# Causal attention: the last normalisation moved from DVE to ACT for three of four batches

**Profiler page.** The page is one execution under the profiler, slowest core; times in us unless marked ns, Lnnn a source line. Parts: engine busy times, 40 slices in busy tenths (PEclk is TensorE's granted clock), DMA queues, the critical chain, the costliest instruction groups (busy, mean ns, idle before and its releaser), DMA issues. The chain is left out here.

```text
span 1700.6 us, 25283 instructions
## 1 busy us (share of the span) xinstructions
PE 1367.4 (80%) x8729; PEld 945.9 (56%) x8729; DVE 1111.8 (65%) x2389; ACT 800.3 (47%) x1380; POOL 513.4 (30%) x571
## 2 busy tenths in 40 slices
PE   2887889649897999955788888888888887549997
PEld 1465555338785888944454455445545442337776
DVE  3679879743355576445878866886687760366786
ACT  3355553324453333220256655665566666355552
POOL 1331706315113455410112112121112221125664
PEclk7888968759997999965689999998999997678999
DMA  4000000209640000069234324432534100100001
GB/s 148 0 1 0 1 1 1 62 1 202 124 109 0 1 0 1 1 158 124 27 115 61 39 39 125 52 45 33 136 40 64 14 3 1 39 13 1 25 25 50
DMA packets 80659, 80.07 MB, mean 47 GB/s; under 512 B 51377, under 2 KB 66529, under 8 KB 77473
## 3 DMA queue, kind: packets, MB, share of 16 engines
q1 hardware_dynamic: 62560, 70.25, 20.4%
q10 hardware_dynamic: 16800, 7.67, 2.3%
q0 software_dynamic: 1184, 0.70, 0.7%
HBM read 56.43 MB, written 20.97 MB: 46 GB/s over the span
## 5 line engine op out<-in xcount | busy, mean ns | idle before, releaser
L1992 ACT ACTIVATE shared<-banks 128x512 f32<-128x512 f32 x576 | 313.2, 597 | 244.5 <-PE banks L1806 237.8
L2112 DVE TENSOR_REDUCE d_top<-banks 128x1 f32<-128x512 f32 (+3 forms) x512 | 275.3, 583 | 95.9 <-PE banks L1839 79.9
L2207 POOL TENSOR_SCALAR_AFFINE_SELECT shared<-shared 128x256 f32<-128x256 f32 (+1 forms) x320 | 115.4, 361 | 561.1 <-ACT shared L1992 553.6
L1806 PE MATMUL banks<-d_queries,d_keys 54*128 54x512 f32 (+3 forms) x768 | 153.5, 438 | 51.7 <-ACT shared L1992 44.8
L1825 PE MATMUL banks<-d_keys,d_queries 52*128 52x512 f32 (+3 forms) x768 | 153.6, 439 | 44.9 <-DMA d_queries<-d_scratch 13.6
L1855 PE MATMUL banks<-shared,d_value 128*17 128x512 f32 (+3 forms) x1536 | 170.7, 537 | 15.7 <-POOL shared L2207 13.3
L1806 PEld LDWEIGHTS banks<-d_queries,d_keys 54*128 54x128 f32 x768 | 69.2, 197 | 198.5 <-ACT shared L1992 155.1
L1825 PEld LDWEIGHTS banks<-d_keys,d_queries 52*128 52x128 f32 x768 | 74.0, 211 | 87.8 <-DVE d_top L2112 31.4
L2112 DVE TENSOR_REDUCE d_top_late<-banks 128x1 f32<-128x256 f32 (+3 forms) x256 | 112.1, 481 | 16.0 <-PE banks L1839 16.0
L1380 POOL TENSOR_TENSOR b_h_lo<-b_act_ring,b_h_hi 128x512 fp32r<-128x512 f32 x64 | 84.5, 1329 | 87.0 <-DVE b_h_hi L1363 87.0
L2540 POOL TENSOR_TENSOR shared<-shared 128x512 f32<-128x512 f32 x64 | 85.3, 1357 | 77.9 <-ACT shared L2419 77.7
(11 more groups left out here) (360 smaller groups left out, 3428.0 us busy)
## 6 DMA issues: line engine op xcount, KB each, us to landing
d_keys<-d_scratch SPq DMA_DIRECT2D x93, 128.0 KB, 6.7
d_queries<-d_scratch SPq DMA_DIRECT2D x93, 128.0 KB, 8.7
d_scratch<-d_part_hi SPq DMA_DIRECT2D x32, 256.0 KB, 2.1
d_scratch<-d_part_lo SPq DMA_DIRECT2D x32, 256.0 KB, 2.1
shared<-in_L_ffn_fc_B_dram SPq DMA_DIRECT2D x23, 256.0 KB, 3.7
c_raw_a<-in_L_ffn_fc_A_dram SPq DMA_DIRECT2D x20, 256.0 KB, 3.6
x<-in_L_attn_x_dram SPq DMA_DIRECT2D x4, 1024.0 KB, 8.4
out_dram<-x SPq DMA_DIRECT2D x8, 512.0 KB, 2.9
```

The lines of the kernel that those rows point to most:

```text
L1806: last = pe.matmul(banks[:, S_BANK + (first + slot) % BANKS, off:off + G - at], keys[rows, quad, p, kt * P:(kt + 1) * P], queries[rows, qu ...
L1992: act.activation(prob[:, n % PROBS, h, :], banks[:, S_BANK + i % BANKS, :], ACT.Exp)\
L2112: dve.tensor_reduce(out, banks[:, MAX_BANK + (HEADS * n + h) % max_ring(unit), off * P:(off + width) * P], AX_X, ALU.max, negate=True)\
L2207: pool.affine_select(out=tri, in_=tri, pattern=pattern, compare_op=ALU.is_ge, fill=0.0, base=0, channel_multiplier=-1).then_inc(s_causal, 1)
```

**Starting point.**

- time, median of 3 runs (lowest, highest): 1709.1 us (1700.24, 1710.6)
- profiled execution: its time, its span: 1702.31 us, 1700.6 us
- mean granted TensorE clock: 0.876
- busy: PE, DVE, ACT, POOL: 80%, 65%, 47%, 30% of the span
- L2158, the eight tiles of four batches: x32, median 406 ns each
- exponentials, L1992: x576, 313.2 us busy
- row maxima, L2112: 275.3 and 112.1 us busy in two groups

**Reference program.**

```python
def _layernorm(x, axis=-1, eps=1e-05):
    m = jnp.mean(x, axis=axis, keepdims=True)
    v = jnp.var(x, axis=axis, keepdims=True)
    return (x - m) / jnp.sqrt(v + eps)
...
def _L1_attn_ref(x, Wq, Wk, Wv, Wo):
    ...
    q = (x @ Wq.T).reshape(b, s, H, HD).transpose(0, 2, 1, 3)
    k = (x @ Wk.T).reshape(b, s, H, HD).transpose(0, 2, 1, 3)
    v = (x @ Wv.T).reshape(b, s, H, HD).transpose(0, 2, 1, 3)
    scores = jnp.einsum('bhqd,bhkd->bhqk', q, k) / jnp.sqrt(jnp.float32(HD))
    ...
    attn = jax.nn.softmax(scores, axis=-1)
    out = jnp.einsum('bhqk,bhkd->bhqd', attn, v)
    out = out.transpose(0, 2, 1, 3).reshape(b, s, d)
    return out @ Wo.T
...
x = x + _layernorm(_L1_attn_ref(_layernorm(x, axis=-1), L1_attn_Wq, ...), axis=-1)
```

**Modification.** In quad 0 of batches 1, 2 and 3, DVE no longer makes the normalised tiles of the batch before. After the reciprocal it computes one more small tensor, shift = -mean * rstd (128x8), and ACT makes the tiles as Identity(y * rstd + shift), four after its exponentials of step 4 and four after those of step 5. The last batch is settled on DVE as it was.

```diff
@@ attention_causal, buffers and semaphores
+        shift2 = sb("d_shift2", [P, BT]), semaphore s_shift2
@@ ACT, attend, after the exponentials of step n
                         if n == 4:
                             mixed_out(b, quad, 0)
                         if n == 3 and settled is not None:
                             settle(settled)
+                        if n in (4, 5) and settled is not None:
+                            output_normed(settled, range(4 * (n - 4), 4 * (n - 4) + 4))
...
+                def output_normed(b, tiles):
+                    act.wait_ge(s_shift2, b + 1)
+                    for t in tiles:
+                        act.activation(y[:, t, :], y[:, t, :], ACT.Identity, bias=shift2[:, t:t + 1],
+                                       scale=rstd2[:, t:t + 1]).then_inc(s_yn, 1)
@@ DVE, attend, ahead of the maxima of step n
                         if settled is not None and n in (4, 5):
                             if n == 4:
                                 output_inverse(settled)
-                            output_normed(range(4 * (n - 4), 4 * (n - 4) + 4))
+                                dve.scalar_tensor_tensor(shift2[:], moments2[:, :, 0], -1.0, rstd2[:], ALU.mult, ALU.mult)\
+                                   .then_inc(s_shift2, 1)
```

More of the change, by code:

```diff
@@ L1548, in attention_causal @@
         stats2, moments2 = sb("d_stats2", [P, BT, 6]), sb("d_moments2", [P, BT, 2])
-        std2, rstd2 = sb("d_std2", [P, BT]), sb("d_rstd2", [P, BT])
+        std2, rstd2, shift2 = sb("d_std2", [P, BT]), sb("d_rstd2", [P, BT]), sb("d_shift2", [P, BT])
         raw = prob[:, 1].rearrange("p h n -> p (h n)").rearrange("p (m a e) -> p m a e", m=4, a=KT)
@@ L1575, in attention_causal @@
         s_ct, s_ct_hi, s_ct_lo, s_o, s_y = (sem("d_" + n) for n in ("ct", "ct_hi", "ct_lo", "o", "y"))
-        s_stat2, s_var2, s_dev2, s_inv2, s_yn, s_x = (
-            sem("d_" + n) for n in ("stat2", "var2", "dev2", "inv2", "yn", "x"))
+        s_stat2, s_var2, s_dev2, s_inv2, s_shift2, s_yn, s_x = (
+            sem("d_" + n) for n in ("stat2", "var2", "dev2", "inv2", "shift2", "yn", "x"))
         S_TILES = [[(0, 0, 0, 0)], [(0, 1, 128, 0), (0, 3, 384, 384)], [(0, 2, 256, 0), (1, 6, 256, 256)],
```

**Effect.** About level: a run takes 0.39% more time than it did.

The kernel after takes 1711.69 us in the median of 19 runs (1705.77 to 1717.65), the kernel before 1705.36 us in 19 runs beside it. The ratio is 1.0039, with a 95% interval of 1.0021 to 1.0057: slower by 6.7 us (3.6 to 9.7). The profiled execution has a span of 1709.8 us at a mean granted clock of 0.88 (before 1700.6 us at 0.876).

A forecast was written before the change was run, and what follows sets the result against it. It took PE, busy for all 6.00 us of steps 5 and 6, as unable to win back delays: 2 us for each of three batches, +6 us, less 1 us for DVE's gain, 1709.1 + 5 = 1714 us, range 1704 to 1720 us.

The forecast's parts named there:

- The price of the tiles: Steps 4 and 5 on ACT: four tiles in a row take 2.08 us, as the same form did elsewhere.
- Where they bite: Steps 5 and 6: PE's second pair of scores 0.5 us, then about 1.9 us late; ACT's step 6 2.4 us late.
- Two microseconds for each of three batches: Quad 0 of batches 1 to 3: PE cannot win the delay back, 2 us a batch, +6 us.
- What DVE gives back: DVE's freed 2 x 1.38 us a batch, less one small operation, mostly becomes waiting for PE; 1 us given back in all.
- The rival, that DVE set the pace: Steps 4 and 5: DVE's maxima set the pace, 2.76 us a batch come off, 1701 us; no separate chance given.

**Why the prediction came out right, and where it was off.**

Main cause: ACT works through its instructions in order, and the change put four tiles in a row, 2.07 us, twice between exponentials for which PE waits. PE may keep only about one pair of scores ahead in its three banks, so it is held up, and in these units it also ran longer at its lower clock. In the three units concerned, the time from the square root to step 6's reciprocal grew from 11.63, 12.34 and 11.59 us to 13.78, 14.41 and 14.03 us, 6.66 us together; the kernel became slower by 6.7 us (3.6 to 9.7). With the same eight tiles set one by one behind the pairs of exponentials, the three stretches were 11.72, 11.72 and 11.66 us, and the whole kernel's ratio to before was 1.0014 (0.9978 to 1.005). With 128 such tiles added to the kernel before, eight in each of its 16 units, it became 61 us slower in fours and 9 us slower singly. It is the grouping that costs, far more than the work.

Point by point:

- The price of the tiles. The forecast took 2.08 us for four from the same form in the first attention; they took 2.07. The Trainium skill gives in "ScalarE: Activation LUTs", What ACT_TABLE_LOAD costs, 186 ns plus 0.833 ns per element plus 93 ns for each per-partition operand: an estimate of 585 ns here, and the trace has 590 to 610 ns for one tile. So a tile of 256 columns with two such operands takes about as long by itself as an exponential of 512 columns (597 ns in the trace).
- Where they bite. The forecast had the first block hidden but for 0.5 us at PE's second pair of scores of step 5, ACT's step 6 late by 2.4 us, and PE's second pair of step 6 late by 1.9 us. Batch 1's unit shows 0.69, 2.31 and 2.15 us.
- Two microseconds for each of three batches. The stretches show 2.15, 2.07 and 2.44 us.
- What DVE gives back. The forecast gave back 1 us in all, which was too much. With the tiles taken off both engines, the three stretches together were 0.39 us shorter than before and the kernel's ratio was 0.9992 (0.9962 to 1.0021). DVE's time became waiting: for PE's scores it waited 5.6 us in batch 1's stretch, before 1.0 us. The rival, that DVE set the pace and 8 us would come off (a ratio of 0.995), falls with this run.
- What the forecast left out: the clock. Its sum used durations of before throughout, although the trace of before has a granted clock of 0.75 in steps 5 and 6. In the traces TensorE stayed at 1.2 GHz for about 10 us of each of the three stretches, before 3.5 to 6.9 us. So it was in eight of the nine units that load a table and have fours (the change, the kernel with the tiles on both engines, and the one with fours in all units), with 10.1 to 11.2 us; the ninth had 6.7 us. Of the fifteen such units with no block or with smaller ones, fourteen stayed at 3.5 to 8.7 us and one, with tiles in twos, reached 10.2 us and a stretch of 14.12 us. In batch 2 the low clock went on past the stretch and took another 1.5 us.

So the sum was near for a reason that it did not have whole. The forecast let PE run at its old speed beside ACT's blocks. In fact the 2.2 us a unit are a hold and a slower PE that overlap. Between two units with about 6.8 us at the low clock, not at the same place, the one with fours took 1.0 us more; in a unit without a table load and with the clock at 0.99, the two blocks cost 2.87 us; and a unit with 10.2 us at the low clock and no fours was already 2.5 us above its fellow of before. How much of the 6.66 us falls to each stays open. That the forecast delays of one unit (0.5, 2.4 and 1.9 us) came so near the measured ones is therefore partly luck. The blocks did not bring the clock down: in slices of a microsecond it fell before the first block in all three units of the change (in batch 1 between 1 and 2 us after the square root, with the block at 4.45 us; in batch 2 between 3 and 4 us, with the block at 4.15 us). That they keep it low, by leaving PE to wait, fits the lengths: with a fall between 1 and 2 us it lasted 6.9 us before (batch 2) and 10.2 us after (batch 1), and with a fall between 3 and 4 us 3.5 us before (batch 1) and over 12 us after (batch 2). The one long stay with tiles in twos says that it also comes about without fours, so this half is argued from counts (eight of nine against one of fifteen) and not isolated by a run.

The predicted 1714 us and its range, 1704 to 1720 us, hold the measured 1711.69 us. The forecast change was +5 us, the measured one +6.7 us (3.6 to 9.7). The level is partly luck as well: the forecast started from 1709.1 us, the median of three runs, and the median of 19 is 1705.36; a start 3.7 us too high and a change 1.7 us too small leave it 2.3 us above the measured time.

**What to carry to other kernels.**

Idle time of an engine counts only in the pieces in which it comes. Before moving work to an engine that looks free, set one block of the work beside one of its waits, and beside what the others may do ahead of it. Here tiles of 0.52 us fitted one at a time into waits for the next pair, and four in a row did not; added singly in all 16 units the same 128 tiles cost 9 us, in fours 61 us. And take relief from an engine as worth something only if another is seen waiting for it: 2.76 us a batch less on DVE was worth 0.13 us.

**What the runs showed of the hardware.**

The same work takes longer where the clock has fallen, and the clock differs from unit to unit. With fours in all 16 units the stretch between the same two reciprocals took 14.92 us at a granted clock of 0.99, 15.33 at 0.89 and 16.49 at 0.77, against 12.05 us at 1.00 without them. And the same program point of one kernel can meet either case: with the tiles in twos the stretch took 11.64 us in one batch (clock 0.85) and 14.12 us in another (0.64). One trace of one unit would have led to either verdict; three units in each of eight traces did not.
